# A turn of edge rows into columns, as a stage of its own or as the head of the aggregation

**Profile.** One profiled execution on the slowest core, in us unless ns is written; L12 is line 12 of the kernel. 1 busy time (PEld: TensorE's weight loads), 2 busy tenths in 40 slices (PEclk: granted clock), 3 DMA queues, 4 the chain that ended last, 5 costly groups with the idle time before them and its releaser, 6 DMA issues. The chain is left out here.

```text
span 2900.7 us, 64696 instructions
## 1 busy us (share of the span) xinstructions
PE 2440.3 (84%) x16588; PEld 1975.7 (68%) x16589; DVE 1886.1 (65%) x4501; ACT 1306.1 (45%) x3100; POOL 1627.3 (56%) x1671
## 2 busy tenths in 40 slices
PE   3957878779878888888888888869999984999998
PEld 3957777734468888888888888845555543777776
DVE  4646777683388777777777777758777764333332
ACT  1326666511335555555555555524444432444444
POOL 2326566421157777777777777711344335666665
PEclk9999999989889999999999999989999997999999
DMA  4847666547357777777777777744455523986775
GB/s 127 221 127 211 204 216 212 153 113 160 98 148 205 201 203 200 202 202 204 202 202 203 203 200 203 201 149 145 120 152 125 147 83 94 217 155 115 129 132 99
DMA packets 312510, 484.59 MB, mean 167 GB/s; under 512 B 147808, under 2 KB 162192, under 8 KB 312387
## 3 DMA queue, kind: packets, MB, share of 16 engines
q0 software_dynamic: 107280, 287.55, 39.6%
q1 hardware_dynamic: 174784, 156.08, 20.3%
q10 hardware_dynamic: 30342, 39.70, 3.9%
HBM read 404.31 MB, written 83.31 MB: 168 GB/s over the span
## 5 line engine op out<-in xcount | busy, mean ns | idle before, releaser
L903 POOL DMA_INDIRECT g<-xp_d,ix x832 | 828.5, 996 | 255.4 <-issue 207.7
L987 PE MATMUL psO<-g,wh 128*128 x5568 | 716.5, 280 | 0.0
L987 PEld LDWEIGHTS psO<-g,wh 128*128 128x128 f32 x5568 | 680.5, 196 | 0.0
L983 PE MATMUL psO<-first,onehot 128*128 128x137 f32 x1856 | 322.6, 297 | 175.3 <-ACT first L969 169.2
L969 ACT ACTIVATE first<-g,first 128x128 f32 x928 | 319.5, 391 | 315.7 <-SPq L885 311.7
L965 ACT ACTIVATE wh<-onehot,first 128x128 f32<-128x128 f32 x928 | 316.4, 388 | 205.8 <-DVE onehot L930 113.1
L983 PEld LDWEIGHTS psO<-first,onehot 128*128 128x128 f32 x1856 | 256.5, 196 | 211.2 <-ACT first L969 191.4
L933 DVE TENSOR_TENSOR wh<-onehot,first 128x512 f32<-128x512 f32 x464 | 321.6, 693 | 48.2
L606 PE MATMUL psV<-t,loT 128*128 128x196 bf16 x2088 | 264.7, 259 | 77.9 <-DVE acc L578 60.6
L950 DVE TENSOR_TENSOR acc<-acc,psO 128x265 f32 x464 | 197.9, 426 | 187.5 <-PE psO L987 171.0
L541 POOL DMA_INDIRECT gs<-as_d,ixC x232 | 221.8, 956 | 148.9 <-DMA ixC<-srcE 86.3
(11 more groups left out here) (274 smaller groups left out, 3634.1 us busy)
## 6 DMA issues: line engine op xcount, KB each, us to landing
x10E<-dlb_d SPq DMA_DIRECT2D x58, 512.0 KB
lob<-lob_d SPq DMA_DIRECT2D x58, 384.0 KB
hib<-hib_d SPq DMA_DIRECT2D x58, 384.0 KB
g<-xp_d,ix POOLq DMA_INDIRECT x832, 3.7
xT_d<-xT ACTq DMA_DIRECT2D x49, 256.0 KB, 4.7
x10E<-xT_d POOLq DMA_DIRECT2D x49, 256.0 KB
xp_d<-x10E ACTq DMA_DIRECT2D x49, 256.0 KB, 3.7
xpF<-xp_d SPq DMA_DIRECT2D x49, 256.0 KB
```

Source lines behind the costliest of these rows:

```text
L903: pool.indirect_dma_start(g[:, s, k].rearrange("p h o -> p (h o)"), None, xp_d, bass.IndirectOffsetOnAxis(ap=ix[:, s, k:k + 1], axis=0)).t ...
L983: nc.tensor.matmul(psO[:, s % 4, 0, 0:HD + 9], onehot[:, w, k], first[:, w, k], start=(k == 0), stop=(k == UT - 1))
L987: last = nc.tensor.matmul(psO[:, s % 4, bank, at:at + HD], wh[:, w, k, h - 1], g[:, bass.ds(slot_of, 1), k, h].rearrange("p a o -> p (a o) ...
```

**Old kernel.**

- median of 3 runs: 2907.32 us (2904.15 to 2914.36)
- profiled execution, its own time: 2902.39 us
- its span: 2900.7 us, mean granted TensorE clock 0.954
- PE, DVE, ACT, POOL busy: 84%, 65%, 45%, 56% of the span
- L903 row gathers, POOL: 832, busy 828.5 us
- L987 and L983 sums, PE: busy 716.5 us and 322.6 us
- stretch 788 to 812 us (the turn): PE busy 19.89, DVE 20.87, ACT 6.20, POOL 7.82 us, granted clock 0.50
- stretch 860 to 960 us (aggregation): PE busy 83.64, DVE 79.18, ACT 55.85, POOL 76.44 us, granted clock 0.98

**Reference program.**

```python
xp = jnp.einsum('ni,hio->hno', x, Wh)
e = a_src[:, src] + a_dst[:, dst]
e = jnp.where(e > 0, e, NEG_SLOPE * e)
alpha = jax.vmap(lambda l: _segment_softmax(l, dst, N))(e)
msgs = xp[:, src]
out_h = jax.vmap(lambda a, m: jax.ops.segment_sum(a[:, None] * m, dst, num_segments=N))(alpha, msgs)
...
h = jnp.transpose(out_h, (1, 0, 2)).reshape(N, OD)
y = h @ W_out.T + b_out
```

**Modification.**

`aggregate` begins with the 20 turn jobs: TensorE transposes into the first two banks of `psO`, VectorE copies them out, and both go on to their own loops when all are copied. SyncE and GpSimd have no wait on the turn, only the ring's. ScalarE zeroes all that the turn does not read; the last memset of VectorE covers two row arrays in place of one, since the first array is now kept inside `acc`, by a copy made late in the softmax. The stage of its own and its barrier are gone.

```diff
@@ softmax_and_project, vector
                         link(nc.vector.tensor_scalar(last1[:, :, GE - 1], car[:, 8], -1.0, 1.0, ALU.mult, ALU.add))
+                        link(nc.vector.tensor_copy(kept_dl, dlR[:]))
@@ aggregate
+                turned, copied, zeroed = sem("turnedD"), sem("copiedD"), sem("zeroedD")
+                zcol = sb(c, "zcol", [P, 1])
+                jobs = [(rows, x10E[:, :, col_of], k) for rows, col_of in order for k in range(2)]
+                pt = psO.rearrange("p a b d -> p (a b) d")
@@ gpsimd
+                        nc.gpsimd.memset(zcol[:], 0.0).then_inc(zeroed, 1)
@@ vector
+                        for n, (rows, to, k) in enumerate(jobs):
+                            dve.wait_ge(turned, n + 1)
+                            nc.vector.tensor_copy(to.rearrange("p (u k) -> p k u", k=2)[:, k], pt[:, n % 2, 0:U]).then_inc(copied, 1)
+                        dve.wait_ge(copied, len(jobs))
                         nc.vector.memset(acc[:, 0:1], 0.0).then_inc(acc_zero, 1)
...
-                                    nc.vector.memset(acc_flat[:, col:col + NC * GE], 0.0).then_inc(acc_zero, 1)
+                                    nc.vector.memset(acc_flat[:, col:col + 2 * NC * GE], 0.0).then_inc(acc_zero, 1)
...
+                        dve.wait_ge(zeroed, 4)
                         pipeline(dve, S, U, [(0, weights), (0, zero), (LAG, add)])
@@ scalar
+                        act.wait_ge(zeroed, 1)
+                        for n, to in enumerate((acc_flat[:, 2 * H * NC * GE:3 * H * NC * GE], acc_flat[:, 3 * H * NC * GE:col], acc_flat[:, col + 2 * NC * GE:NT * AW])):
+                            nc.scalar.copy(to, zcol[:].to_broadcast([P, to.shape[1]])).then_inc(zeroed, 1)
@@ tensor
+                        for n, (rows, to, k) in enumerate(jobs):
+                            if n >= 2:
+                                pe.wait_ge(copied, n - 1)
+                            for q in range(NC):
+                                last = nc.tensor.transpose(pt[:, n % 2, q * CP:(q + 1) * CP], rows[:, q, slice(k, None, 2)], ident[0:CP, 0:CP])
+                            last.then_inc(turned, 1)
+                        pe.wait_ge(copied, len(jobs))
@@ build
+                kept_dl = penf
                 phase(softmax_and_project)
...
-                order = [(dlR[:], 0)] + [(aR[:, h], c) for h, c in ((1, 1), (2, 2), (3, 3), (0, 4))] + [(aR[:, H + h], 5 + h) for h in range(H)] + [(last1, 9)]
-                phase(rows_to_edges, [(rows, x10E[:, :, c]) for rows, c in order], "D",
-                      (acc_flat[:, 3 * H * NC * GE:col], acc_flat[:, 2 * H * NC * GE:3 * H * NC * GE], acc_flat[:, col + NC * GE:NT * AW]), True)
+                order = [(kept_dl, 0)] + [(aR[:, h], c) for h, c in ((1, 1), (2, 2), (3, 3), (0, 4))] + [(aR[:, H + h], 5 + h) for h in range(H)] + [(last1, 9)]
```

**Estimate beforehand.** The prediction took GpSimd's issue of 832 gathers to bound the aggregation, so the 17th gather's shift counts in full. 18 us earlier minus 1.5 us gave 16.5 us less: 2891 us, range 2884 to 2899.

**Effect.** The edit saved 0.56% of the run time.

The changed kernel took 2889.34 us, median of 10 runs (2884.58 to 2900.6), against 2907.2 us, median of 10 runs (2902.87 to 2914.36), of the kernel before: ratio 0.9944, 95% interval 0.9929 to 0.9958, so about 16 us less, or 12 to 21 by the interval; the two medians lie 17.9 us apart. Its profiled execution took 2888.48 us, with a span of 2886.8 us against 2900.7.

A forecast was written before the change was run, and what follows sets the result against it.

The forecast's parts named there:

- GpSimd as the bound: Mid-aggregation, GpSimd sets the pace: in 800 us, 616 gathers busy 612.8 us plus 152.6 us issue; other engines have some 15% slack.
- 1.28 us for each gather: Mid-aggregation, the time GpSimd was said to need for each gather, busy time and its own issue time together.
- a ring of 16 gathers: Aggregation head: the ring holds 8 groups, 16 gathers, out by about 811.5 us; the 17th waits for the first unit's sum.
- forecast 2.5 us after the start of the turn: Turn start: first index load goes out at 788.2 us, first gather about 2.5 us later, near 791, instead of 815.17.
- The term of 18 us for the 17th gather: Aggregation head: first sum near 818 us in place of 824.6, so the 17th gather moves from 836.4 to about 818.5.
- the copies of the turn would not be hindered by gathers: Turn: stays bound by its 20 copies of 1.125 us each and ends near 811.8 us.
- The rival of copies twice as long: Turn: gathers and copies hinder each other, copies take twice 1.125 us, first sum 22 us later, about 2913 us; slower 0.03.
- ScalarE's zeroing: Aggregation head: the zeroing given to ScalarE was said to end before the turn.
- The 1.5 us taken off: First 16 units: little faster than the gathers while VectorE zeroes, and doubled last memset adds 1 us; 1.5 us off for both.
- the two sums: Whole kernel: the gain of 18 us for the 17th gather, and 16.5 us after 1.5 us is taken off.
- The sum: Whole kernel: 18 - 1.5 = 16.5 us less.
- the forecast of 2891: Whole kernel: predicted 2891 us, range 2884 to 2899; faster by over 0.3% given 0.87.

**Why the prediction was right, and which of its terms were off.**

The main cause of the measured 16 us (ratio 0.9944, 0.9929 to 0.9958) is that GpSimd, whose chain of 832 row gathers sets the length of the aggregation, no longer idles through the turn of rows into columns. The 17th gather left 17.4 us earlier, counted from the start of the turn (30.89 us in place of 48.25), and the stage ended 17.35 us earlier. With GpSimd made to wait for the turn and all else of the change kept, the kernel took 1.0011 of the time before (0.9998 to 1.0025): no gain was left, and 14.4 of the 17.35 us were gone from the stage. The other 3.0 us of the stage go with what that kernel kept, the merged stage and the zeroing moved off GpSimd; its time shows nothing of them.

- GpSimd as the bound held. In 800 us of the middle its gathers were busy 612.8 us before and 613.2 after, with about 155 us of issue time and hardly a wait, while TensorE waited some 115 us for operands in both. The prediction's 1.28 us for each gather does not follow from its two terms, which give (612.8 + 152.6) / 616 = 1.24 us; from one gather to the next it is 800 / 616 = 1.30 us. The forecast time does not rest on it. The Trainium skill (DMA: Bandwidth & Descriptors, SWDGE vs HWDGE vs iDMA) says that for DMAs issued from GpSimd software on that engine computes the descriptors; the trace fits that, with 0.99 us of GpSimd for a gather on average. What GpSimd does in that time, or whether a full queue holds it up for part of it, no run separates.
- That the gather buffers, a ring of 16 gathers, and not the start of the first gather, limit the gain held, and is the step that carries the number. The first gather came 22.9 us earlier, the 17th only 17.4, since the ring was full at 811.36 us and its first slot came free with the first sum at 817.55. With 7.8 us of zeroing put back on GpSimd ahead of its gathers the first gather left 4.1 us later, and the stage did not get longer (1098.96 us against 1099.64). With 8 turn jobs added the first gather left as early as ever, and the stage got 11.0 us longer.
- The first gather was forecast 2.5 us after the start of the turn and left 4.11 us after it, as it waited for its index load. This did not matter, for the same reason: the ring was full before a slot came free.
- The term of 18 us for the 17th gather held: from 836.42 to 818.34 us it is 18.1, of which 0.7 is that the turn began earlier in this trace.
- That the copies of the turn would not be hindered by gathers held: two take 2.08 us with gathers beside them and 2.09 before. The rival of copies twice as long did not come about. ScalarE's zeroing ended at 800.71 us, before the last copy at 810.93, as forecast.
- The 1.5 us taken off, for VectorE still zeroing tiles in the first 16 units and for the memset twice as long, is the term that was mis-sized: it was not there. From the 17th gather to the next stage it is 1068.75 us after and 1068.74 before. GpSimd's waits for a free slot after that one were 0.3 us each at most. The time cannot tell the two sums apart, as the interval of 12 to 21 us holds both 16.5 and 18.
- The sum has no term for what comes after the stage. In the two profiled runs that part took 999.7 us in place of 995.5, so the spans differ by 13.9 us only. Whether the change costs anything there is not shown: the profiled run of the kernel before was 4.8 us faster than the median of its ten runs and that of the changed kernel 0.9 us faster, and the medians differ by 17.9 us. That the time of 2889.34 us lies within 2 us of the forecast of 2891 is in part luck, at this spread of the runs.

Of these 4.2 us, 2.3 lie at the head of the next stage: from its first instruction on GpSimd to the first one of its row statistics it is 35.07 us before and 37.33 after. TensorE's eight matmuls for the bias row took 5.43 us there in place of 3.59, at a lower granted clock. Their lines and those of the first row statistics on GpSimd, before and after:

```profile
1917.72 3.59 PE L1393 MATMUL psXF<-woT,bhT 128*1 128x512 f32 x8 [0.91 <-DVE woT L1212]
...
1940.23 0.61 POOL L1183 TENSOR_TENSOR rstdF<-veF,halfneg 128x1 f32<-128x1 f32 x1 [33.04 <-DVE veF L1265]
```

```profile
1900.12 5.43 PE L1415 MATMUL psXF<-woT,bhT 128*1 128x512 f32 x8 [0.78 <-DVE woT L1234]
...
1924.42 0.60 POOL L1205 TENSOR_TENSOR rstdF<-veF,halfneg 128x1 f32<-128x1 f32 x1 [35.31 <-DVE veF L1287]
```

The two stretches in the windows view, the kernel before and then the changed one (PE busy, PEld, DVE, ACT, POOL, granted clock, DMA share, GB/s), each 13 to 17 us after the stage begins:

```profile
1918.00:1922.00 4.00, 3.32 (x8) 0.50 (x6) 3.01 (x7) 0.00 (x0) 0.00 (x0) 1.00 1.06 317
```

```profile
1900.00:1904.00 4.00, 3.88 (x5) 0.59 (x6) 2.78 (x8) 0.00 (x0) 0.00 (x0) 0.52 1.06 316
```

The median of these matmuls went from 592 ns to 893. In three more kernels that have the turn at the head of the aggregation (gathers held back until after the turn, zeroing put back on GpSimd, 8 turn jobs more) it was 768, 1039 and 1034 ns, and the head of the next stage took 36.77, 38.22 and 37.95 us. That is one trace of the kernel before against four with the merged stage: enough to see where the microseconds went, not to say that the change causes it, and no run was made for it. The other 1.9 us lie further behind and were not followed to a line.

**What to carry to other kernels.**

When one engine's row of operations sets the length of a stage, look for the time at the head in which it idles, and give it work as far ahead as its buffers reach. What it gains is the shift of the first operation that needs a buffer back, not the shift of its first operation. Beyond that point the head's own length counts again: here 9.1 us more of turn cost the stage 11.0 us, while zeroing that put the first gather back by 4 us cost nothing.

**What the runs showed of the hardware that was not expected.**

Eight matmuls with the same code and shapes took 3.59 us in the kernel before and 6.10 us in the one with zeroing put back on GpSimd, 1.7 times as long. The granted clock was 1.00 in the first and 0.50 through most of the second, which are its levels of 2.4 and 1.2 GHz, and one 128x512 product took 592 ns against 1039 in the median. TensorE had stood idle for 9.97 and 10.92 us before the stage's first transposes. In the kernel before, the clock was 0.64 on average over these transposes and had risen when the eight matmuls began; in the other it was 0.50 over the transposes and rose towards the end of the eight. Why it rose sooner in the one no run shows. The Trainium skill (TensorE: Matmul & The Clock Gate, Part 1: The HAM clock gate) says that the throttled state is the default and that activity releases it; the traces agree, with 0.50 during the transposes that follow the idle time of the changed kernel and 1.00 at the end of its eight matmuls. The head of this stage took 35.07 us in one trace and 36.8 to 38.2 in four others, most of the difference in these matmuls, which is worth knowing when a gain of a few microseconds is to be read from one profile.
